# Softmax attention with q and k projected transposed, placed by transfers, and four heads of a kv head as the unit

### What does this kernel compute?

```python
def attention(x, w_qkv, w_out):
    qkv = x @ w_qkv
    q, k, v = jnp.split(qkv, [NQ * HD, (NQ + NKV) * HD], axis=-1)
    ...
    q = apply_rope(q, cos, sin)
    k = apply_rope(k, cos, sin)
    k = jnp.repeat(k, REP, axis=2)
    v = jnp.repeat(v, REP, axis=2)
    ...
    scores = jnp.einsum('bhqd,bhkd->bhqk', q, k) / jnp.sqrt(jnp.float32(HD))
    scores = jnp.where(causal[None, None], scores, jnp.finfo(scores.dtype).min)
    attn = jax.nn.softmax(scores, axis=-1)
    out = jnp.einsum('bhqk,bhkd->bhqd', attn, v)
    ...
    return out @ w_out
```

### What was edited?

q and k are projected with their features on partitions and both tiles' tokens in the free dimension, first and second member of each rope pair in two banks. The 192 inputs are taken as 128 and two halves of 64 rows (`project2`, `project2_halves`). v is projected by itself (`values`). After rope the q and k lie with 32 rows per head half; SyncE issues 36 transfers a sequence that place them within SBUF as the scores need them (`place`). The unit is four heads of one kv head, six units a sequence; even and odd heads use rows 0 to 63 and 64 to 127 and write different banks of `sc4`. P is not divided: `weigh` multiplies it by v and by a matrix of ones, and `divide` takes the quotient into `oT`, in place of ScalarE's copy. `norm1` and the score's scale are folded into the weights and the rope table. The residual rows go out in four pieces instead of one at the end, and the first experts' weights in ten pieces. In the diff only the added lines are shown where functions are replaced; what they replace stands above.

```diff
...
         def sem(name):
             return ctx.enter_context(nc.semaphore(name))
 
-        bank = [ctx.enter_context(nc.psum_tensor(f"bank{i}", [128, 512], F32)) for i in range(5)]
-        proj = ctx.enter_context(nc.psum_tensor("proj", [128, 3, 512], F32))
+        sc4 = ctx.enter_context(nc.psum_tensor("sc4", [128, 4, 512], F32))
+        proj = ctx.enter_context(nc.psum_tensor("proj", [128, 2, 512], F32))
+        spare_bank = ctx.enter_context(nc.psum_tensor("spare_bank", [128, 512], F32))
+        o_bank = ctx.enter_context(nc.psum_tensor("o_bank", [128, 512], F32))
+        bank = [sc4[:, i, :] for i in range(4)] + [spare_bank]
...
+            def place(b, n):
+                g, u = GROUPS[n], b % 2
+                sp.wait_ge(s_rot, NGR * b + n + 1)
+                wait(sp, s_sc2, NPU * (b - 1))
+                for e in range(2):
+                    for half in range(2):
+                        to = slice(HD * e + 32 * half, HD * e + 32 * half + 32)
+                        if g == NKV:
+                            for h in range(NKV):
+                                sp.dma_start(kT[to, u, h, :], rot[32 * h:32 * h + 32, n % 2, half, :]).then_inc(s_placed[g], 16)
+                        else:
+                            for m in range(2):
+                                lo = HD * e + 32 * m
+                                sp.dma_start(qT[to, u, g, m, :], rot[lo:lo + 32, n % 2, half, :]).then_inc(s_placed[g], 16)
             orow = out.rearrange("b t d -> t b d")
+            Hv = H[:].rearrange("p (b h) d -> p b h d", h=2)
...
+            def rotate(b, n):
+                w = KW if GROUPS[n] == NKV else QW * 1
+                pool.wait_ge(s_turn, NGR * b + n + 1)
+                if n >= 2:
+                    pool.wait_ge(s_placed[GROUPS[n - 2]], PLACED[GROUPS[n - 2]] * (b + 1))
+                else:
+                    wait(pool, s_placed[GROUPS[n + 2]], PLACED[GROUPS[n + 2]] * b)
+                k = n % 2
+                pool.tensor_tensor(rot[0:w, k, 0, :], turn_c[0:w, k, 0, :], turn_s[0:w, k, 1, :], ALU.add)
+                pool.tensor_tensor(rot[0:w, k, 1, :], turn_c[0:w, k, 1, :], turn_s[0:w, k, 0, :], ALU.add).then_inc(s_rot, 1)
...
+            def exponent(b, s):
+                w = (T, S)[s // NKV]
+                wait_apart(act, s_shift, NPU * b + s + 1)
+                if s >= 2:
+                    wait_apart(act, s_tp, NPART * b + last_part(s - 2))
+                elif not isinstance(b, int) or b:
+                    wait_apart(act, s_tp, NPART * (b - 1) + last_part(NPU + s - 2))
+                for e in range(2):
+                    for m in range(2):
+                        ins = act.activation(pr[:, s % 2, e, m * w:(m + 1) * w], sc4[0:T, 2 * (s % 2) + e, m * w:(m + 1) * w], ACT.Exp,
+                                             bias=shift[:, s % 2, e, m:m + 1])
+                    ins.then_inc(s_pr, 1)
+            def pT_copy(b, s, part=0):
+                q = last_part(s) - 1 if s < NKV else last_part(s) - 2 + part
+                act.wait_ge(s_tp, NPART * b + q + 1)
+                if q < 4:
+                    wait(act, s_pv, NPU * (b - 1) + (NPU, 4, 5, 5)[q])
+                else:
+                    act.wait_ge(s_pv, NPU * b + (0, 0, 0, 0, 1, 2, 3, 4, 4)[q])
+                act.copy(pT[:, PBUF[q], :], PT2[0:T, 0:2 * S]).then_inc(s_pT, 1)
...
+            def rope(b, n):
+                x, w, k = (1, KW, n % 2) if GROUPS[n] == NKV else (0, QW, n % 2)
+                dve.wait_ge(s_proj, NGR * b + n + 1)
+                wait(dve, s_rot, NGR * b + n - 1)
+                src = proj[0:w, :, 0:S]
+                dve.tensor_tensor(turn_c[0:w, k], src, turn[0:w, x, 0, :].unsqueeze(1).broadcast_to([w, 2, S]), ALU.mult)
+                dve.tensor_tensor(turn_s[0:w, k], src, turn[0:w, x, 1:3, :], ALU.mult).then_inc(s_turn, 1)
+            def peak(b, s):
+                w = (T, S)[s // NKV]
+                dve.wait_ge(s_sc2, NPU * b + s + 1)
+                src = sc4[0:T, 2 * (s % 2):2 * (s % 2) + 2, 0:2 * w].rearrange("p e (m t) -> p e m t", m=2)
+                dve.tensor_reduce(shift[:, s % 2], src, AX, ALU.max, negate=True).then_inc(s_shift, 1)
+            def divide(b, s):
+                j, g = s // NKV, s % NKV
+                dve.wait_ge(s_pv, NPU * b + s + 1)
+                if g == 0:
+                    wait(dve, s_wo, 2 * b - 1 + j)
+                ch.link(dve.reciprocal(rden[:], o_bank[:, S:2 * S]))
+                dve.tensor_tensor(oT[:, j, 2 * g:2 * g + 2, :], o_bank[:, 0:S].rearrange("p (m t) -> p m t", m=2),
+                                  rden[:].rearrange("p (m t) -> p m t", m=2), ALU.mult).then_inc(s_oT, 1)
...
+            def project2(b, u, n):
+                g = GROUPS[n]
+                lo, w = NKV * QW if g == NKV else g * QW, KW if g == NKV else QW
+                for c in range(2):
+                    pe.matmul(proj[0:w, c, 0:S], w3[:, c, lo:lo + w], xrT[:, u, c, :], start=True, stop=False, skip_group_check=True)
+            def project2_halves(b, u, n):
+                g = GROUPS[n]
+                lo, w = NKV * QW if g == NKV else g * QW, KW if g == NKV else QW
+                pe.matmul(proj[0:w, 0, 0:S], w3[KH:128, 2, lo:lo + w], xrT[KH:128, u, 1, :], start=False, stop=True,
+                          skip_group_check=True)
+                pe.matmul(proj[0:w, 1, 0:S], w3[0:KH, 2, lo:lo + w], xrT[0:KH, u, 0, :], start=False, stop=True,
+                          skip_group_check=True).then_inc(s_proj, 1)
+            def values(b, u):
+                lo = NKV * QW + KW
+                for c in range(2):
+                    pe.matmul(proj[0:T, c, 0:VW], xrT[:, u, c, c * T:(c + 1) * T], w3[:, c, lo:lo + VW], start=True, stop=False,
+                              skip_group_check=True)
+            def values_halves(b, u):
+                lo = NKV * QW + KW
+                pe.matmul(proj[0:T, 0, 0:VW], xrT[KH:128, u, 1, 0:T], w3[KH:128, 2, lo:lo + VW], start=False, stop=True,
+                          skip_group_check=True)
+                pe.matmul(proj[0:T, 1, 0:VW], xrT[0:KH, u, 0, T:S], w3[0:KH, 2, lo:lo + VW], start=False, stop=True,
+                          skip_group_check=True).then_inc(s_vproj, 1)
+            def masks(b, s):
+                w = (T, S)[s // NKV]
+                wait(pe, s_pr, NUNIT * b + 2 * s - 2)
+                for e in range(2):
+                    dst = sc4[0:T, 2 * (s % 2) + e, 0:2 * w].rearrange("p (m t) -> p m t", m=2)
+                    pe.matmul(dst[:, :, w - T:w], ident_b[:], causal_b[:].unsqueeze(1).broadcast_to([T, 2, T]),
+                              start=True, stop=False, skip_group_check=True)
+            def scores2(b, u, s):
+                j, g = s // NKV, s % NKV
+                w = (T, S)[j]
+                if s == 0:
+                    pe.wait_ge(s_placed[NKV], PLACED[NKV] * (b + 1))
+                if s < NKV:
+                    pe.wait_ge(s_placed[g], PLACED[g] * (b + 1))
+                for m in range(2):
+                    for e in range(2):
+                        lo = HD * e
+                        ins = pe.matmul(sc4[0:T, 2 * (s % 2) + e, m * w:(m + 1) * w], qT[lo:lo + HD, u, g, m, j * T:(j + 1) * T],
+                                        kT[lo:lo + HD, u, g, 0:w], start=False, stop=m == 1, skip_group_check=True)
                 ins.then_inc(s_sc2, 1)
...
+            def transpose_p(b, s, part=0):
+                j = s // NKV
+                q = last_part(s) - 1 if j == 0 else last_part(s) - 2 + part
+                pe.wait_ge(s_pr, NUNIT * b + 2 * s + (2 if j == 0 else part + 1))
+                wait(pe, s_pT, NPART * b + q)
+                for n in range(4):
+                    e, lo = (n // 2, (n % 2) * T) if j == 0 else (part, (n % 2) * S + (n // 2) * T)
+                    ins = pe.transpose(PT2[0:T, n * T:(n + 1) * T], pr[:, s % 2, e, lo:lo + T], ident[0:T, 0:T])
                 ins.then_inc(s_tp, 1)
+            def weigh(b, u, s):
+                j, g = s // NKV, s % NKV
+                q = last_part(s) - 1
+                pe.wait_ge(s_pT, NPART * b + q + 1)
+                wait(pe, s_oT, NPU * b + s)
+                for den in range(2):
+                    for blk in range(j + 1):
                         for e in range(2):
+                            src = pT[:, PBUF[q], e * S:(e + 1) * S] if j == 0 else pT[:, PBUF[q - 1 + e], blk * S:(blk + 1) * S]
+                            ins = pe.matmul(o_bank[HD * e:HD * e + HD, den * S:(den + 1) * S],
+                                            ones_v[:] if den else val[:, u, blk, g * HD:(g + 1) * HD],
+                                            src, start=blk == 0, stop=blk == j, skip_group_check=True)
                 ins.then_inc(s_pv, 1)
...
+            def fill(b, u, s, prev, nxt, group):
+                if s == 0 and nxt is not None:
+                    transpose_xr(nxt)
+                if s == 1 and prev is not None:
```

(198 more changed lines are left out.)

408 lines of the change are left out of this document (115 added, 293 removed).

### Where does the old version spend its time?

How to read it: one execution, slowest core, us unless ns; L and a number is a source line. 1 busy time by engine, 2 the same in 40 slices (tenths; PEclk the granted TensorE clock), 3 DMA queues, 4 the chain that set the end, 5 groups by cost and what they waited for, 6 DMA issues and landing times.

```text
span 1106.2 us, 24126 instructions
## 1 busy us (share of the span) xinstructions
PE 956.8 (86%) x6808; PEld 687.7 (62%) x6809; DVE 632.6 (57%) x2132; ACT 450.2 (41%) x1666; POOL 425.2 (38%) x569
## 2 busy tenths in 40 slices
PE   0049989999999999999999999999508999999994
PEld 0038878888677777777776777777404655555552
DVE  4477844555676787868785587877432333233231
ACT  3121211211455555555554455555203444444441
POOL 3146852423422234444442344443331333333333
PEclk9999988999999999999996899999758999999997
DMA  3421244000050000000000000000245222222320
GB/s 100 131 83 49 59 114 168 0 0 0 2 215 1 2 7 11 9 8 11 11 11 7 5 11 11 11 11 12 56 121 166 43 43 44 41 42 43 45 36 4
DMA packets 40464, 48.16 MB, mean 44 GB/s; under 512 B 10011, under 2 KB 37136, under 8 KB 39524
## 3 DMA queue, kind: packets, MB, share of 16 engines
q1 hardware_dynamic: 24452, 34.68, 9.9%
q0 software_dynamic: 14784, 11.86, 6.5%
q10 hardware_dynamic: 1152, 0.80, 0.3%
HBM read 31.60 MB, written 17.26 MB: 44 GB/s over the span
## 4 chain that ended last, share of the span: by engine, by line
PE 58%; DMA 21%; issue 6%; DVE 6%; SPq 5%; POOL 2%; POOLq 1%; ACT 1%; DVEq 0%; ACTq 0%
DMA out<-ys,stream_rows 18%; PE proj L1452 12%; PE bank L1474 10%; PE bank L1516 6%; PE bank L1496 5%; PE bank L1370 4%; PE bank L1483 4%; PE bank L1347 4%; PE proj L1459 3%; PE proj L1393 3%; PE bank L1470 2%; SPq L377 2%; PE proj L1382 2%; SPq L440 2%; PE bank L1533 1%
## 5 line engine op out<-in xcount | busy, mean ns | idle before, releaser
L632 POOL DMA_INDIRECT out<-ys,stream_rows x60 | 92.8, 1547 | 192.2 <-DVE ys L1305 150.4
L556 POOL TENSOR_TENSOR rot<-rope_c,rope_s 88x320 f32<-88x320 f32 x96 | 82.3, 857 | 201.7 <-DVE rope_s L1113 199.6
L1452 PE MATMUL proj<-wqkv,xrT 96*88 96x384 f32 x384 | 146.6, 506 | 0.7 <-ACT xrT L711 0.7
L732 ACT ACTIVATE pr<-bank,shift 88x88 f32<-88x88 f32 (+1 forms) x384 | 137.1, 365 | 18.6 <-DVE shift L1123 18.5
L1474 PE MATMUL bank<-qkT 64*88 64x88 f32 (+1 forms) x768 | 126.8, 293 | 0.0
L741 ACT COPY pT<-bank 88x352 f32<-88x352 f32 (+1 forms) x160 | 67.1, 420 | 138.2 <-PE bank L1483 137.6
L1121 DVE TENSOR_REDUCE mx<-bank 88x2 f32<-88x352 f32 (+1 forms) x160 | 77.3, 483 | 59.5 <-PE bank L1474 52.9
L1474 PEld LDWEIGHTS bank<-qkT 64*88 64x88 f32 x768 | 87.0, 156 | 19.9 <-issue 6.4
L1305 DVE TENSOR_SCALAR ys<-bank,wv_ 128x192 f32<-128x192 f32 x60 | 25.1, 418 | 125.1 <-DMA out<-ys,stream_rows 124.4
L1132 DVE TENSOR_TENSOR pr<-pr,rden 88x352 f32<-88x352 f32 (+1 forms) x160 | 79.9, 499 | 6.0 <-DVE rden L1130 0.6
L1665 PEld LDWEIGHTS bank<-wdn,hT 128*128 128x128 f32 x360 | 56.8, 189 | 41.6 <-issue 41.6
(11 more groups left out here) (201 smaller groups left out, 1929.5 us busy)
## 6 DMA issues: line engine op xcount, KB each, us to landing
stream_rows<-rows_d SPq DMA_DIRECT2D x60, 98.0 KB, 1.9
wgu<-in_wgu SPq DMA_DIRECT2D x2, 2880.0 KB, 13.7
wdn<-in_wdn SPq DMA_DIRECT2D x2, 2304.0 KB, 11.8
wgu<-in_wgu SPq DMA_DIRECT2D x2, 1728.0 KB, 8.5
X<-in_x SPq DMA_DIRECT2D x4, 750.0 KB
all_scores<-scores_d SPq DMA_DIRECT2D x4, 488.3 KB
H<-sorted_d SPq DMA_DIRECT2D x8, 132.0 KB
out<-H SPq DMA_DIRECT2D x1, 1056.0 KB
```

The source lines that it names most:

```text
L556: pool.tensor_tensor(rot[:, c % 2, 0:QKW], rope_c[:, c % 2], rope_s[:, c % 2], ALU.add)
L632: pool.indirect_dma_start(out=out.rearrange("b t d -> (b t) d"), out_offset=bass.IndirectOffsetOnAxis(ap=xg[:, slot, D:D + 1].bitcast(I32) ...
L732: ins = act.activation(pr[:, k % 2, n * w:(n + 1) * w], SC2[k % 2][0:T, n * w:(n + 1) * w], ACT.Exp, bias=shift[:, k % 2, n:n + 1], scale= ...
L1452: ins = pe.matmul(proj[0:T, g, 0:GW], xrT[:, u, k, j * T:(j + 1) * T], wqkv[:, k, g, :], start=k == 0, stop=k == 1)
```

### What were the times without the change?

| | before |
|---|---|
| time, median of 3 | 1109.05 us |
| the profiled execution: time / span | 1108.02 / 1106.2 us |
| mean granted TensorE clock | 0.951 of full speed |
| TensorE busy | 956.8 us (86%) |
| VectorE busy | 632.6 us (57%) |
| ScalarE busy | 450.2 us (41%) |
| GpSimd busy | 425.2 us (38%) |

### What was expected?

TensorE, busy 298.37 of 300 us, sets the attention's time: 30.6 - 3.2 - 1.7 - 3.4 + 2.1 = 24.4 us a batch, plus 4 of waits, 28.4; 35 us less over 16 batches. Forecast 1075 us, range 1035 to 1125.

### Faster or slower?

Run time went up by 6.9%.

The changed kernel takes 1188.62 us (median; 1179.75 to 1198.26) where the kernel before takes 1108.61 us: 1.0689 times as long, 95% interval 1.0621 to 1.0758. The forecast was 1075 us, faster. Ratios here leave disturbed runs out, so they are not always the quotient of two medians.

What follows compares the result with a forecast made beforehand.

Steps and rivals of the forecast that it cites:

- TensorE's work: Attention batch on TensorE: cheaper projections 3.2 us, dropped transposes 1.7, paired scores 3.4, less 2.1 added, from 30.6 to 24.4 us.
- the rival named as the strongest: Attention's 64-row pairs do not overlap, adding some 4 us a batch and ending at 1138 us; no separate chance given.
- The projection of a group of q: Projections of a batch: 4 x 528 columns for q and k and 576 for v, 4.5 us instead of 7.7.
- The two products of a unit: P's sums double the 0.6 us products of P and v, tile by tile 3.5 to 5.6 us a batch.
- The waits that the order gives back: Turns of P through one PSUM bank: an estimated 0.65 us each, six or seven a batch, about 4 us.
- Neither becomes the limit: VectorE (no scaling of P, no shift copies) and ScalarE (no accumulator read) get lighter, so neither limits; no size given.
- The first placement: First transfers that place q and k: cost some 4 us once.
- the earlier writing of the residual rows: Residual rows written earlier: gives back about the 4 us that the first placement costs.
- the transfers: Transfers that place q and k in the attention run a batch ahead and should hide; no size given.

### Why was the prediction wrong?

The prediction said 1075 us, 34 us faster; the kernel became 80 us slower, 1188.62 us. The main cause is TensorE's clock: in the new order its waits crowd together, and behind such stretches the clock was granted at half speed. In the stretch of 300 us inside the attention it was 0.82 against 0.95 before. With products that nobody reads put into nearly all of these waits, and nothing taken away, the clock there was 0.99 and the kernel took 1141.27 us, 47 us less. A batch at the full clock was not made shorter by that (31.5 us instead of 31.06), so the gain is the clock's. The kernel before had itself spent 24 us of the attention at the lower level, at which the same four matmuls of a projection take 1.33 us instead of 0.70; so an estimated 12 us of the 47, at most, are no part of the 80, and some 35 or more are. The rest is waits: they ate the whole saving, and more in the batches with the router.

1. *TensorE's work, which was to fall from 30.6 to 24.4 us a batch.* Nearly right. The halves of 64 rows overlap (both start within 0.01 us), so the rival named as the strongest, 1138 us for pairs that do not overlap, did not come; that the kernel became slower all the same is no merit of that rival. The work is about 26 us: in the run with the product of P and v moved, a batch took 30.56 us at the full clock, less some 4.6 us of waits by the distances of starts. The projection of a group of q takes 1.11 us, 0.70 for the full rows and 0.41 for the halves, where 0.89 was counted (528 columns at 1.68 ns). The two products of a unit take 0.74 us in the first tile and 1.34 in the second, 6.2 us a batch where 5.6 was counted.

2. *The waits that the order gives back, 4 us a batch.* Right for the wait that it named, and short by those that it did not. In a batch of the changed kernel without the router, at the full clock, TensorE waits eight times. One of each kind (start, us, what, count; in brackets the idle time before and its releaser):

```profile
356.72 0.48 PE L1526 MATMUL spare_bank<-ident,pr 88*88 88x88 f32 x4 [0.63 <-ACT pT L777]
357.74 0.82 PE L1539 MATMUL o_bank<-pT,val 88*64 88x176 f32 x8 [0.54 <-ACT pT L777]
...
366.00 2.18 PE L1547 MATMUL proj<-wout,oT 128*88 128x192 f32 x12 [0.46 <-DVE turn_s L1136]
...
375.74 0.51 PE L1555 MATMUL proj<-ident,mrow 88*96 88x88 f32 x4 [0.78 <-DVE turn_s L1136]
```

   Six of the eight are turns of P (0.54 us four times, 0.63 and 0.33), as many as forecast. Their price was right too: from the start of a unit's transposes to that of its product there are 1.05 us, of which the transposes need about 0.34, so 0.7 against an estimate of 0.65. The other two, 0.46 and 0.78 us, are waits for rope, for which the sum had no term. So such a batch took 31.06 us where 28.4 was forecast, some 1.5 us by work and the rest by waits, and nothing is left of the gain. With the product moved behind the next projection, on the kernel without reciprocals, most waits for P were gone and a batch took 30.56 us instead of 30.1: others took their place, for the residual add, for the copy of m, for rope. Which chain sets those 30 us was not settled.

3. *"Neither becomes the limit", of VectorE and ScalarE.* This step failed, for VectorE, though its busy time did fall, from 632.6 to 604.4 us over the program. The division of the output costs one reciprocal per unit, 1.256 us for 128 x 176, where the prediction had no term at all; the product beside it, as large, takes 0.341 us. The group in the changed kernel's page (count; busy us, mean ns; idle before):

```profile
L1151 DVE RECIPROCAL rden<-o_bank 128x176 f32<-128x176 f32 x96 | 120.5, 1256 | 116.6 <-PE o_bank L1539 91.9
```

   VectorE works in order, and rope, for which TensorE waits, stands behind the reciprocal and, in every second batch, behind the router's steps. There TensorE stood for 1.17 and 3.07 us. With the reciprocals left out the longer pause was 1.13 us, and the kernel took 1137.99 us in the median of five runs (1120.28 to 1147.53). The Trainium skill, "VectorE: DVE Perf Modes", section "First, the fixed hardware budget", says that the reciprocal is an iterated divide with a repeat count of 8. The trace agrees in kind: from 88 x 2 at 155 ns in the kernel before to 128 x 176 at 1256 ns it is 6.3 ns a column, against 341 ns for the whole of the product.

4. *The clock.* This is the other step that failed: the prediction took every price from rows at the full clock and asked nothing of it. In the kernel before TensorE is busy almost without a break, and the clock fell once in the attention: behind a pause of 1.63 us at 588 us it was 0.50 for 24 us. TensorE's timeline there, then those 24 us (length; busy us of PE, PEld, DVE, ACT and POOL; clock, DMA share, GB/s):

```profile
589.79 0.51 PE L1526 MATMUL bank<-ident,mrow 88*96 88x88 f32 x4 [1.63 <-DVEq L1139]
```

```profile
592.00:616.00 24.00, 24.00 (x109) 15.87 (x108) 10.32 (x34) 8.62 (x42) 8.55 (x12) 0.50 0.03 9
```

   These rows were there to be asked about. After the change the clock fell ahead of the first scores, and from about 410 us on in every pair of batches. The Trainium skill, "TensorE: Matmul & The Clock Gate", section "What's actually happening", says that the clock has two states, and that the gate goes by how busy TensorE has lately been. The trace agrees: it shows 0.50 and 1.00, and the level rose when the waits were filled.

5. *The start and the end.* The first placement was to cost 4 us and the earlier writing of the residual rows to give that back. The first scores start 11.2 us later: four waits for rope of 1.06 us in the first projections, 3.47 us for the first transfers, and the lower clock that set in between them. The rest, from the last count of the router, is 13.0 us shorter (306.3 to 293.3); that it is the residual rows was not tried. In the middle of the stage TensorE waits for none of the transfers, as forecast.

The sum, roughly: 11 us at the start, 13 us given back at the end, some 47 us that came back with the clock, and as the remainder some 35 us in the 16 batches, waits less the work saved.

### What carries over to other kernels?

Before a change takes work from the engine that sets the time, ask of the trace whether its clock holds because it never waits: if the new order leaves gaps, price the remaining work at the lower level too. Read an in-order engine by what stands in its queue ahead of the operation that the critical engine waits for, not by its share; a batch in which a second job shares that queue is the one to look at. And a run that only adds unread work in the waits tells the cost of a clock from the cost of the waits.

### What was not expected of the hardware?

- Adding work made the kernel faster twice: 1188.62 to 1156.71 us with products in the long pauses, and to 1141.27 us with products in the short waits as well.
- A long pause isn't needed for the clock to fall: with products in the long pauses it still fell four times in 300 us in which no wait was longer than 0.9 us, and with the product of P and v moved, waits of 0.90 and 0.54 us, one behind the other, stood before a fall, while waits of 0.3 to 0.8 us in the first batches of the changed kernel left it at 1.00 (320 to 400 us).
- A reciprocal on VectorE from PSUM costs 1.256 us where a product of the same shape costs 0.341 us.
